# Second graph convolution: the last first-layer round and the sixth group of edge matrices are issued ahead of the pick of the second chosen group

## The chip, the cores and the metric

The kernel runs on one NeuronCore of a Trainium2 chip. Its time is the device time of one execution in microseconds (us). Inside the core five engines run their own instruction streams and meet at semaphores: TensorE (PE in the profile, its weight loads PEld), VectorE (DVE), ScalarE (ACT), GpSimd (POOL) and SyncE (SP, which here issues plain DMAs).

## The reference, cut to what matters

The program is a four-layer graph network on 6250 nodes and 206250 edges that are sorted by target. The change touches the second layer alone, an edge-conditioned convolution. For each edge a small network makes a 16x16 matrix out of six edge features, and the source node's row is multiplied by it:

```
w = jax.nn.relu(efeat @ W1 + b1) @ W2 + b2        # E x 256, hidden width 64
w = w.reshape(E, IN_DIM, OUT_DIM)                 # 16 x 16 for each edge
msg = jnp.einsum('ei,eio->eo', h[src], w)
agg = jax.ops.segment_sum(msg, dst, num_segments=N)
```

## The kernel before, in words

The stage "nnconv" (lines 1408 to 1782) walks over 62 blocks of 26 edge columns, 128 edges to a column. Every engine has its own `step`, and `walk` runs it: the first two and last two blocks unrolled, the others two to a turn of a hardware loop.

For block k the work is this.

- **Source rows.** GpSimd's `gather` (L1500 to 1512) copies 18 columns of row numbers and issues 18 indirect DMAs, one for each column, into one of two buffers `got`. In the first eight blocks `put_quads` adds a few indirect DMAs for a later layer. The other 8 columns are not gathered: they are "chosen" by one-hot matrices in two groups of four columns, g = 0 and 1. For a group, ScalarE (L1635, L1639) and for the second group VectorE too (L1716) build `hot`; TensorE's `summed` (L1558, 14 matmul records) gives candidates in the one PSUM bank `nnconv_acc`; VectorE's `mask` (L1724) keeps the right one as `held`; TensorE's `picked` (L1571, 8 records) sums it into `nnconv_sel`; ScalarE's `moved` (L1617) copies that beside the gathered columns.
- **The edge network.** `hidden` (L1531, 8 records) does the first layer in two rounds, q = 0 and 1, into the same two PSUM banks, so round 1 waits until ScalarE's `rectified` (L1625) has read round 0. `matrices` (L1543, 8 records for g = 0 to 5, four for g = 6) makes the edge matrices of two column pairs in one of two PSUM pairs `nnconv_w`; call g waits until VectorE's `times` of call g-2 has read its buffer.
- **Messages.** VectorE multiplies matrix and source row (`times`, L1740), adds up (`total`, L1748), adds the bias part (L1768) and ends the block with a running sum over the edges (L688). ScalarE stores that (`stored`, L1653), copies the next bias part (`biased`, L1660) and sets flags (L692).

TensorE works on the next block's chosen groups and first layer between this block's edge matrices. Its order within a step is: matrices 0 and 1, picked(next, 0), matrices 2, summed(next, 1), matrices 3, hidden(next, 0), matrices 4, picked(next, 1), matrices 5, hidden(next, 1), matrices 6, summed(after next, 0). VectorE's order is: mask(next, 0); times 0, 1, total 0, 1; times 2, 3, total 2, 3; mask(next, 1); times 4, 5, total 4, 5; its part of `hot`; times 6, total 6; bias, running sum. ScalarE's order, in which "at" is TensorE's next block, is: stored, biased, flagged, moved(at, 0), the first group of `hot` (seven squares and two rectifications), rectified(at, 0), moved(at, 1), rectified(at, 1), the second group of `hot`. Within an engine nothing overtakes: an instruction that waits holds all that follow it. SyncE loads keys two blocks ahead once a block's second mask is done, then edge features once both hidden rounds are done, and writes the running sums out.

Of the kernel before, what the change touches and what calls it, by code (L numbers as in the profile page):

```python
# [104 lines left out]
def gnn_kernel(nc, a, out):  # L105
# [29 lines left out]
    with ctx:  # L135
# [132 lines left out]
        def walk(e, n, step, ch=None, per=0, head=0, tail=2):  # L268

            for k in range(head):  # L270
                step(At(k))
            with e.Fori(0, (n - head - tail) // 2) as i:
                if ch:
                    ch.loop(i, 2 * per)
                step(At(head, i))
                step(At(head + 1, i))
            if ch:
                ch.end((n - head - tail) // 2)
            for k in range(n - tail, n):
                step(At(k))  # L280
# [383 lines left out]
        def turn_wait(e, s, value):  # L664


            e.wait_ge(s, value)
            e.sem_inc(s_turns, 1)
# [741 lines left out]
        with c:  # L1410
# [33 lines left out]
            with nc.Block() as block:  # L1444
# [71 lines left out]
                @block.tensor  # L1516
                def _(e):
                    e.wait_ge(s_w, 16 * (10 + NBLK))
                    e.sem_inc(s_acc, 2)
                    e.sem_inc(s_sel, 2)  # L1520

                    def hidden(at, q):

                        if q == 0:
                            turn_wait(e, s_ef[at.b], at.half(64, 64))

                        turn_wait(e, s_relu, at.of(2 * QT, 2 * q + 2))
                        for half, w in enumerate(WT):
                            for t in range(2):
                                r0 = lane[half][t]  # L1530
                                e.matmul(pt[half][t * H1:(t + 1) * H1, 0:w], W1[r0:r0 + 7, :],  # L1531
                                         ef[at.b].rearrange("k j p -> k (j p)")[r0:r0 + 7, q * w:(q + 1) * w],
                                         start=True, stop=True).then_inc(s_t[half][t], 1)

                    def matrices(at, g):

                        upto = min(2 * g + 2, JJ) * P
                        rounds = 1 if upto <= WT[0] else 3 if upto <= PAIRS[0][1] * P + WT[1] else 4
                        turn_wait(e, s_relu, at.of(2 * QT, rounds + 2))
                        turn_wait(e, s_msg, at.of(NG, g + 1))  # L1540
                        to = pw[(at.b * NG + g) % 2]
                        for j in range(2 * g, min(2 * g + 2, JJ)):
                            mm = [e.matmul(to[:, t * 512 + (j - 2 * g) * 256:t * 512 + (j - 2 * g + 1) * 256],  # L1543
                                           tT[at.b][t * H1:(t + 1) * H1, j * P:(j + 1) * P], W2[t * H1:(t + 1) * H1, :],
                                           start=True, stop=True) for t in range(2)]
                        for t in range(2):
                            mm[t].then_inc(s_edge[t], 1)

                    def summed(at, g):

                        q = (at.b * GN + g) % 2
                        turn_wait(e, s_hot, at.of(GN, g + 1))
                        if BY_ACT[g] < NC:
                            turn_wait(e, s_chosen, at.of(1, 1))
                        turn_wait(e, s_mask, at.of(GN, g + 1))
                        for n in range(NC):
                            for part in range(NEXACT):
                                mm = e.matmul(pacc[:, :],  # L1558
                                              pieces[:, part, n * NBLK:(n + 1) * NBLK, :].rearrange("p b f -> p (b f)"),
                                              hot[q][:, n, :], start=n + part == 0,  # L1560
                                              stop=n == NC - 1 and part == NEXACT - 1)
                        mm.then_inc(s_acc, 1)

                    def picked(at, g):

                        q = (at.b * GN + g) % 2
                        turn_wait(e, s_mask, at.of(GN, g + 2))
                        turn_wait(e, s_moved, at.of(GN, g + 2))
                        for j in range(GW):
                            at_col = q * GW * 2 * D + j * 2 * D  # L1570
                            mm = e.matmul(psel[:, at_col:at_col + 2 * D], held[q][:, j * P:(j + 1) * P], pick2[:, :],  # L1571
                                          start=True, stop=True)
                        mm.then_inc(s_sel, 1)

                    def step(at):
                        nxt = at.plus(1)
                        more = at.k < NB - 1
                        matrices(at, 0)
                        matrices(at, 1)
                        if more:  # L1580
                            picked(nxt, 0)
                        matrices(at, 2)
                        if more:
                            summed(nxt, 1)
                        matrices(at, 3)
                        if more:
                            hidden(nxt, 0)
                        matrices(at, 4)
                        if more:
                            picked(nxt, 1)  # L1590
                        matrices(at, 5)
                        if more:
                            hidden(nxt, 1)
                        matrices(at, 6)
                        if at.k < NB - 2:
                            summed(at.plus(2), 0)

                    for q in range(QT):
                        hidden(At(0), q)
                    for g in range(GN):  # L1600
                        summed(At(0), g)
                        picked(At(0), g)
                    summed(At(1), 0)
                    walk(e, NB, step)

                @block.scalar
                def _(e):
# [4 lines left out]
                    def moved(at, g):  # L1612
                        q = (at.b * GN + g) % 2
                        if g == 0 and at.k >= 2:
                            e.wait_ge(s_run[at.b], at.half(1, 0))
                        e.wait_ge(s_sel, at.of(GN, g + 3))
                        e.copy(got[at.b][:, JN + g * GW:JN + (g + 1) * GW, :].rearrange("p j f -> p (j f)"),  # L1617
                               psel[:, q * GW * 2 * D:(q + 1) * GW * 2 * D]).then_inc(s_moved, 1)

                    def rectified(at, q):  # L1620
                        for half, w in enumerate(WT):
                            c0 = PAIRS[half][0] * P + q * w
                            for t in range(2):
                                e.wait_ge(s_t[half][t], at.of(QT, q + 1))
                            e.activation(tT[at.b][:, c0:c0 + w], pt[half][:, 0:w], ACT.Relu).then_inc(s_relu, 1)  # L1625
# [23 lines left out]
                    def stored(at):  # L1649

                        e.wait_ge(s_run[at.b], at.half(1, 1))
                        e.wait_ge(s_kept[at.b], at.half(1, 1))
                        e.copy(run[at.b][:, :, :], by_edge(runT[at.b][:, :, 1:])).then_inc(s_out, 1)  # L1653

                    def biased(at):

                        for part, (j0, j1, _) in enumerate(PARTS):
                            e.wait_ge(s_got_of[part][at.b], at.half(16 * (j1 - j0), 16 * (j1 - j0)))
                        e.wait_ge(s_moved, at.of(GN, GN + 2))
                        e.copy(bias_part[:, :, :], by_feature(got[at.b][:, :, D:])).then_inc(s_bias, 1)  # L1660

                    def step(at):
                        more = at.k < NB - 1
                        if at.k >= 2:
                            stored(at.plus(-2))
                        biased(at.plus(-1))
                        flagged(at)
                        moved(at, 0)
                        if more:
                            chosen(at.plus(1), 0)  # L1670
                        rectified(at, 0)
                        moved(at, 1)
                        rectified(at, 1)
                        if more:
                            chosen(at.plus(1), 1)

# [761 lines left out]
        with c:  # L2438
# [389 lines left out]
            more = sbl("more", [P, C, T2])  # L2828
# [213 lines left out]
```

## Time and profile before

| | us |
|---|---|
| median of three runs | 8973.12 |
| lowest and highest run | 8966.02, 8974.08 |
| span of the profiled execution, first to last instruction | 8951.1 |
| TensorE busy | 7229.0 (81%) |
| VectorE busy | 7510.0 (84%) |
| ScalarE busy | 4799.3 (54%) |
| GpSimd busy | 6388.3 (71%) |

The profile gives for the profiled execution its span of 8951.1 us; the timed runs lie 14.9 to 23.0 us above that, the median 22.0, since they count what lies around the first and the last instruction. The shares of the table are means over four layers with different limits; the stage of the change takes the stretch from about 1346 to 2921 us and is read from its own rows. "Idle before" is the time in which an engine stood still ahead of an instruction, with what released it; PEclk is the granted TensorE clock, 1.00 for 2.4 GHz and 0.50 for 1.2 GHz.

### The profile page before, as it was taken

To read this page: it belongs to the slowest core of one execution; us is meant where nothing else is said; L and a number is where in the kernel's file an instruction comes from. 1 tells how busy PE (TensorE), PEld (TensorE's weight loads), DVE (VectorE), ACT (ScalarE), POOL (GpSimd) and SP (SyncE) were. 2 spreads that over 40 slices of the span, in tenths; PEclk is the share of its full clock that TensorE was granted. 3 is DMA by queue.
4 is the path that set the end of the run, shared out by engine and by line. 5 is a ranking of instruction groups with operands and counts; after the bars stand their busy time and mean duration, and the time that the engine had idled before them with its cause. 6 is when DMAs were issued, how large, how long until landed. Compare 5 with 4: busy or idle time off the path is not lost. (4 is left out here: it accounts for less than half of the span.)

```text
span 8951.1 us, 135582 instructions
## 1 busy us (share of the span) xinstructions
PE 7229.0 (81%) x35152; PEld 4078.3 (46%) x35152; DVE 7510.0 (84%) x11807; ACT 4799.3 (54%) x7730; POOL 6388.3 (71%) x6335
## 2 busy tenths in 40 slices
PE   3888857888888088888888889488888888888884
PEld 3776744555555055555555555233333333333331
DVE  7999956777777388888888888499999999999997
ACT  5999956666666056556666656233333333333333
POOL 6777767777776577777777777376777777677674
PEclk9899967888887589999999999789999999999997
DMA  4222221121111111111111111122222222222223
GB/s 154 65 64 61 64 40 44 45 45 46 46 45 38 20 28 28 33 28 33 28 31 29 29 32 17 20 65 82 75 75 76 75 82 76 75 76 75 81 77 99
DMA packets 499695, 493.19 MB, mean 55 GB/s; under 512 B 181075, under 2 KB 396906, under 8 KB 498731
## 3 DMA queue, kind: packets, MB, share of 16 engines
q1 hardware_dynamic: 299595, 371.60, 12.5%
q0 software_dynamic: 199904, 119.78, 9.7%
q14 instruction: 171, 1.40, 0.1%
q8 instruction: 25, 0.41, 0.0%
HBM read 240.96 MB, written 249.95 MB: 55 GB/s over the span
## 5 line engine op out<-in xcount | busy, mean ns | idle before, releaser
L2525 POOL DMA_INDIRECT attn_got<-tab,attn_line x1760 | 1925.6, 1094 | 778.7 <-issue 504.4
L1983 POOL DMA_INDIRECT sheaf_got<-tab,sheaf_idx x1612 | 1692.1, 1050 | 489.9 <-issue 474.8
L2578 PE MATMUL attn_q<-attn_X,ident 128*128 128x512 f32 x3520 | 1716.2, 626 | 101.1 <-ACT attn_S L2658 92.5
L2072 PE MATMUL sheaf_acc<-sheaf_hot_hi,sheaf_wide 128*128 128x392 bf16 x6696 | 1350.5, 344 | 282.7 <-DVE sheaf_hot_hi L2275 280.9
L1508 POOL DMA_INDIRECT nnconv_got<-tab,nnconv_idx x1116 | 1081.9, 969 | 400.0 <-issue 320.9
L2578 PEld LDWEIGHTS attn_q<-attn_X,ident 128*128 128x128 f32 x3520 | 651.4, 198 | 1190.6 <-issue 1190.6
L2715 DVE TENSOR_TENSOR attn_T<-attn_w,attn_got 128x1024 f32<-128x1024 f32 x880 | 1054.5, 1220 | 150.4 <-PE attn_w L2569 115.2
L2658 ACT COPY attn_S<-attn_q 128x512 f32<-128x512 f32 x440 | 255.9, 582 | 1530.4 <-PE attn_q L2585 1530.4
L1173 POOL DMA_INDIRECT gcn_got<-tab,gcn_idx x868 | 825.9, 952 | 302.3 <-issue 274.7
L2072 PEld LDWEIGHTS sheaf_acc<-sheaf_hot_hi,sheaf_wide 128*128 128x128 bf16 x6696 | 653.6, 106 | 819.1 <-issue 489.7
L1267 PE MATMUL gcn_acc<-gcn_hot,pieces 128*128 128x512 f32 x2604 | 740.2, 442 | 193.9 <-ACT gcn_hot L1321 126.6
L2569 PE MATMUL attn_w<-src_hi 32*128 32x512 f32 x3520 | 567.1, 715 | 274.7 <-DVE attn_T L2715 273.7
L1197 DVE SCALAR_TENSOR_TENSOR gcn_hot<-gcn_key,key_of,gcn_one 128x512 fp32r<-128x512 f16 x1116 | 750.4, 743 | 4.2 <-DMA gcn_blk<-src_blk 4.2
L1740 DVE TENSOR_TENSOR nnconv_prod<-nnconv_w,nnconv_got 128x1024 f32<-128x1024 f32 x434 | 490.6, 1143 | 268.0 <-PE nnconv_w L1543 267.4
L1267 PEld LDWEIGHTS gcn_acc<-gcn_hot,pieces 128*128 128x128 f32 x2604 | 541.1, 214 | 323.7 <-issue 202.3
L2134 ACT ACTIVATE sheaf_zT<-sheaf_z,sheaf_b 128x832 f32<-128x832 f32 x248 | 223.2, 951 | 721.6 <-PE sheaf_z L2024 721.6
L2072 PE MATMUL sheaf_acc<-sheaf_hot_act,sheaf_wide 128*128 128x392 bf16 x2976 | 607.4, 343 | 0.0
L1543 PE MATMUL nnconv_w<-nnconv_W,nnconv_tT 64*128 64x256 f32 x3224 | 536.5, 461 | 3.5 <-DVE nnconv_prod L1740 3.5
L1558 PE MATMUL nnconv_acc<-nnconv_hot,pieces 128*128 128x512 f32 x1736 | 527.8, 464 | 11.7 <-ACT nnconv_hot L1639 11.7
L2748 DVE SCALAR_TENSOR_TENSOR attn_T<-attn_T,attn_tops 128x1024 f32<-128x1024 f32 x440 | 533.2, 1212 | 0.0
L2755 DVE SCALAR_TENSOR_TENSOR attn_X<-attn_T,attn_X 128x1024 f32<-128x1024 f32 x440 | 527.2, 1220 | 1.3 <-ACT attn_X L2639 1.3
L2275 DVE TENSOR_SCALAR sheaf_hot_hi<-sheaf_number,src_hi 128x784 bf16<-128x784 f16 x1116 | 478.2, 429 | 51.3 <-PE sheaf_acc L2072 32.8
(508 smaller groups left out, 13738.5 us busy)
## 6 DMA issues: line engine op xcount, KB each, us to landing
sums<-attn_S SPq DMA_DIRECT2D x110, 1024.0 KB, 5.2
tops<-attn_S SPq DMA_DIRECT2D x110, 512.0 KB, 3.0
attn_got<-tab,attn_line POOLq DMA_INDIRECT x1760, 2.4
sheaf_got<-tab,sheaf_idx POOLq DMA_INDIRECT x1612, 2.4
gcn_key<-src_key SPq DMA_DIRECT2D x62, 384.0 KB
gcn_blk<-src_blk SPq DMA_DIRECT2D x62, 384.0 KB
nnconv_got<-tab,nnconv_idx POOLq DMA_INDIRECT x1116
nnconv_key<-src_key SPq DMA_DIRECT2D x62, 256.0 KB
```

The lines of the kernel that those rows point to most:

```text
L1173: e.indirect_dma_start(out=got[at.b][:, j, :], out_offset=None, in_=tab[0], in_offset=indices(idx[at.b], j)).then_inc(s_got[at.b], 16)
L1197: hit = e.scalar_tensor_tensor(out=hot[q][:, n, :].rearrange("p (j m) -> p j m", j=GW), in0=key[at.b][:, g, :].rearrange("p (j m) -> p j m ...
L1267: mm = e.matmul(pacc[q][:, :], pieces[:, part, n * NBLK:(n + 1) * NBLK, :].rearrange("p b f -> p (b f)"), hot[q][:, n, :], start=n + part ...
L1508: e.indirect_dma_start(out=got[at.b][:, j, :], out_offset=None, in_=tab[1], in_offset=indices(idx[at.b], j)).then_inc(s_got_of[part][at.b] ...
L1543: mm = [e.matmul(to[:, t * 512 + (j - 2 * g) * 256:t * 512 + (j - 2 * g + 1) * 256], tT[at.b][t * H1:(t + 1) * H1, j * P:(j + 1) * P], W2[ ...
L1983: e.indirect_dma_start(out=got[at.b][:, j, D:D + T2], out_offset=None, in_=tab[2], in_offset=indices(idx[at.b], j)).then_inc(s_got[half][a ...
L2072: mm = e.matmul(pacc[k][:, 0:HH], wide[at.b][half][:, part, col, :], hot[:, k * HH:(k + 1) * HH], start=False, stop=False, skip_group_chec ...
L2525: e.indirect_dma_start(out=got[at.b][:, 4 * q + n, :], out_offset=None, in_=tab[3], in_offset=indices(ids[:, q, n, :], D + 2)).then_inc(s_ ...
L2569: e.matmul(pw[n // 2][:, n % 2 * 512:(n % 2 + 1) * 512], efT[at.b][n * RW:(n + 1) * RW, q, :], Wc[n * RW:(n + 1) * RW, :], start=True, sto ...
L2578: e.matmul(to, ident[:, :], X[:, q, :, n, :], start=n == 0, stop=False)
L2715: e.tensor_tensor(T[at.b][:, q, :, 2 * half:2 * half + 2, :].rearrange("p t n (i o) -> p n t i o", o=D), pw[half].rearrange("p (n t i o) - ...
L2748: e.scalar_tensor_tensor(out=Tb[:, q, 0, :, :], in0=Tb[:, q, 0, :, :], scalar=1.0, in1=ptop[:, q, None, :].to_broadcast([P, 4, CH]), op0=A ...
```

## The change

Two engines' orders are changed, no operation is added or taken away. On TensorE the second group's `picked` moves behind `matrices` 5 and the second round of `hidden`; on ScalarE `moved` of that group moves behind the second round of `rectified`.

```
                         matrices(at, 4)
-                        if more:
-                            picked(nxt, 1)
                         matrices(at, 5)
                         if more:
                             hidden(nxt, 1)
+                            picked(nxt, 1)
                         matrices(at, 6)
...
                         rectified(at, 0)
+                        rectified(at, 1)
                         moved(at, 1)
-                        rectified(at, 1)
```

## Rows read from the trace of the kernel before

**Rows 1.** Busy time by engine over 51 blocks: stretch, its length, engines, PEclk, DMA.

```profile
1646.00:2906.50 1260.50, 1102.93 (x5702) 723.87 (x5703) 994.77 (x1121) 835.94 (x1160) 902.54 (x971) 0.81 0.19 44
```

**Rows 2.** Timeline of VectorE: start, duration, operation; running sums, blocks 9 and 60.

```profile
1642.79 1.08 DVE L688 TENSOR_TENSOR_SCAN nnconv_runT<-nnconv_flags,nnconv_msgT 128x432 f32<-128x432 f32 x1
...
2902.74 1.06 DVE L688 TENSOR_TENSOR_SCAN nnconv_runT<-nnconv_flags,nnconv_msgT 128x432 f32<-128x432 f32 x1
```

**Rows 3.** Groups by line, 1646 to 2906 us: busy, mean ns | idle before, releasers.

```profile
L1740 DVE TENSOR_TENSOR nnconv_prod<-nnconv_w,nnconv_got 128x1024 f32<-128x1024 f32 x308 | 371.3, 1220 | 224.7 <-PE nnconv_w L1543 224.1 <-DVE nnconv_runT L688 0.3
...
L1571 PE MATMUL nnconv_sel<-nnconv_pick,nnconv_held 128*128 128x32 f32 x814 | 130.3, 309 | 155.5 <-DVE nnconv_held L1724 154.6 <-issue 0.4
```

**Rows 4.** Timeline of VectorE, one block; in brackets the idle time and its releaser.

```profile
2139.61 0.75 DVE L1724 SCALAR_TENSOR_TENSOR nnconv_held<-nnconv_blk,blk_of,nnconv_acc 128x512 f32<-128x512 f16 x1 [0.70 <-DVE nnconv_runT L688]
...
2147.47 1.23 DVE L1740 TENSOR_TENSOR nnconv_prod<-nnconv_w,nnconv_got 128x1024 f32<-128x1024 f32 x1 [1.46 <-PE nnconv_w L1543]
...
2150.87 0.73 DVE L1724 SCALAR_TENSOR_TENSOR nnconv_held<-nnconv_blk,blk_of,nnconv_acc 128x512 f32<-128x512 f16 x1
2151.52 1.22 DVE L1740 TENSOR_TENSOR nnconv_prod<-nnconv_w,nnconv_got 128x1024 f32<-128x1024 f32 x1
2154.83 1.23 DVE L1740 TENSOR_TENSOR nnconv_prod<-nnconv_w,nnconv_got 128x1024 f32<-128x1024 f32 x1 [2.09 <-PE nnconv_w L1543]
...
2163.25 0.75 DVE L1724 SCALAR_TENSOR_TENSOR nnconv_held<-nnconv_blk,blk_of,nnconv_acc 128x512 f32<-128x512 f16 x1 [0.31 <-DVE nnconv_runT L688]
```

**Rows 5.** Timeline of TensorE, the end of one block and the next block.

```profile
2126.67 1.89 PE L1571 MATMUL nnconv_sel<-nnconv_pick,nnconv_held 128*128 128x32 f32 x8 [2.64 <-DVE nnconv_held L1724]
2128.49 2.08 PE L1543 MATMUL nnconv_w<-nnconv_W,nnconv_tT 64*128 64x256 f32 x8
...
2133.34 4.87 PE L1558 MATMUL nnconv_acc<-nnconv_hot,pieces 128*128 128x512 f32 x14
...
2142.70 3.53 PE L1558 MATMUL nnconv_acc<-nnconv_hot,pieces 128*128 128x512 f32 x14
...
2147.23 0.97 PE L1531 MATMUL nnconv_t<-nnconv_ef,nnconv_W 7*64 7x448 f32 x8
2148.13 1.13 PE L1543 MATMUL nnconv_w<-nnconv_W,nnconv_tT 64*128 64x256 f32 x8
2151.95 1.05 PE L1571 MATMUL nnconv_sel<-nnconv_pick,nnconv_held 128*128 128x32 f32 x8 [2.69 <-DVE nnconv_held L1724]
```

**Rows 6.** Timeline of ScalarE, the same block.

```profile
2149.56 0.90 ACT L1625 ACTIVATE nnconv_tT<-nnconv_t 128x448 f32<-128x448 f32 x2
...
2156.42 0.93 ACT L1625 ACTIVATE nnconv_tT<-nnconv_t 128x448 f32<-128x448 f32 x2 [3.12 <-PE nnconv_t L1531]
```

**Rows 7.** Busy time by stretches of 2 us; PEclk is third from the end.

```profile
2125.00:2127.00 2.00, 0.33 (x2) 0.36 (x2) 2.00 (x3) 0.25 (x1) 1.39 (x3) 0.77 0.05 8
...
2135.00:2137.00 2.00, 2.00 (x7) 1.59 (x7) 1.84 (x5) 1.97 (x3) 1.53 (x2) 0.67 0.09 19
...
2152.00:2154.00 2.00, 2.00 (x16) 1.74 (x16) 0.74 (x1) 0.27 (x1) 1.57 (x2) 0.85 0.50 96
...
2160.00:2162.00 2.00, 2.00 (x9) 1.38 (x7) 1.68 (x5) 1.82 (x1) 1.70 (x2) 0.95 0.12 16
```

**Rows 8.** The first convolution, where TensorE's dense group follows its stop: timeline, then stretches.

```profile
818.14 5.03 PE L1267 MATMUL gcn_acc<-gcn_hot,pieces 128*128 128x512 f32 x14 [2.48 <-ACT gcn_hot L1321]
...
818.00:820.00 2.00, 1.86 (x6) 1.52 (x7) 2.00 (x4) 1.89 (x7) 1.39 (x3) 0.69 0.12 26
...
822.00:824.00 2.00, 2.00 (x21) 1.83 (x20) 0.79 (x2) 1.97 (x7) 1.61 (x2) 0.95 0.08 8
```

**Rows 9.** Groups of GpSimd: 1400.2 to 1574.6, 1647.5 to 2337.6, 2337.7 to 2858.6 us.

```profile
L1508 POOL DMA_INDIRECT nnconv_got<-tab,nnconv_idx x108 | 104.7, 969 | 36.9 <-issue 30.8 <-POOL nnconv_idx L1502 3.6 <-DVE nnconv_prod L1740 2.4
...
L1508 POOL DMA_INDIRECT nnconv_got<-tab,nnconv_idx x522 | 505.2, 968 | 178.0 <-issue 149.3 <-POOL nnconv_idx L1502 22.0 <-DVE nnconv_prod L1740 6.6
...
L1508 POOL DMA_INDIRECT nnconv_got<-tab,nnconv_idx x378 | 367.6, 972 | 146.1 <-issue 107.9 <-DVE nnconv_prod L1740 35.4 <-POOL nnconv_idx L1502 2.8
```

More of the change, by code:

```diff
@@ L1588, in step @@
                         matrices(at, 4)
-                        if more:
-                            picked(nxt, 1)
                         matrices(at, 5)
@@ L1593, in step @@
                             hidden(nxt, 1)
+                            picked(nxt, 1)
                         matrices(at, 6)
@@ L1671, in step @@
                         rectified(at, 0)
+                        rectified(at, 1)
                         moved(at, 1)
-                        rectified(at, 1)
                         if more:
```

## The prediction

> **What bounds the kernel now.** I read first the busy time by engine over the stage's regular part [rows 1]: TensorE 1103 of 1260 us, VectorE 995, ScalarE 836, GpSimd 903, so nobody is busy throughout, and the granted clock is 0.81, which puts 38% of the time at 1.2 GHz. The block length comes from the running sums that end blocks 9 and 60 [rows 2]: 1259.95 us for 51 blocks, 24.70 us each. The groups by line then show where VectorE stands: 224.1 us in 51 blocks, 4.39 a block, in front of a multiplication that waits for edge matrices. TensorE for its part stands 155.5 us, 3.05 a block, in front of a pick that waits for VectorE's mask [rows 3]. Two engines wait for each other in turn: the block is a loop through both.
>
> The timelines of one block show the loop [rows 4, 5]. Its first mask starts at 2139.61. Multiplication 3 starts 7.86 us later, after 1.46 us of waiting. The second mask starts at 2150.87; only then can TensorE go on with its pick at 2151.95, after standing 2.69 us, and matrices 5 stand behind that pick. Multiplication 4 starts at 2151.52 and multiplication 5, which wants matrices 5, at 2154.83, after 2.09 us of waiting. The next block's first mask follows at 2163.25, 8.42 us after multiplication 5.
>
> The clock by stretches [rows 7] adds what a stop does. In the block before, 0.77 over 2125 to 2127 and 0.67 over 2135 to 2137 put 1.2 GHz from about 2126.1 to 2136.3, 10.2 us, around the restart at 2126.67 that followed a 2.64 us stop [rows 5]. In this block 0.85 and 0.95 put it from about 2153.4 to 2160.2, 6.8 us, beginning 1.4 us after the restart. The mean agrees: 38% of 24.70 is 9.4 us a block.
>
> Last I looked for what stands right behind this loop. From 1647.5 to 2337.6 GpSimd's gathers, 18 a block, run on: 522 of them are 29 blocks, 23.80 us each, and of their 178.0 us idle 149.3 are put down to issue, 22.0 to its own column of row numbers and only 6.6 to VectorE [rows 9]. From 2337.7 on 35.4 us are put down to VectorE, and 378 gathers, 21 blocks, take 24.81 us each: GpSimd has run its two buffers ahead and is held up. So the gathers alone can't do a block in under 23.80 us.
>
> **The change part by part.** *Matrices 5 ahead of the pick (TensorE).* What they need is there: their first-layer chunk came a block ago, and multiplication 3, whose buffer they overwrite, started at 2147.47 and lasted 1.23, while matrices 4 end at 2149.26 [rows 4, 5]. They would run from 2149.3 to 2150.3 instead of behind the pick. Multiplication 5 then follows multiplication 4 directly, at some 2152.7 (duration 1.22, from 2151.52) and not at 2154.83. That takes 2.1 us out of this block. Over all blocks the wait is 4.39, of which some 1.5 lies at multiplication 3, so I take 2.9 us. With nothing late elsewhere a block would last 24.70 - 2.9 = 21.8 us.
>
> *The second hidden round ahead of the pick.* It waits for ScalarE's first rectification, which ends at 2149.56 + 0.90 = 2150.46 [rows 6], 0.2 us after matrices 5. It takes 0.9 us (2147.23 to the next start at 2148.13, [rows 5]) and ends at about 2151.5; the mask lets the pick start at 2151.95 as before. Queued behind the hidden round on TensorE are the pick, matrices 6 and the next dense group (the 14 records of `summed`), and VectorE waits for none of them before multiplication 6, which has two sums and its part of the one-hot in front of it. So this new wait can grow by some 2 us, an estimate, before it costs anything. I take nothing; the bounds are 0 and, if ScalarE comes 5 us late, the 2.9 us again.
>
> *ScalarE's order.* In this block it stood 3.12 us in front of the second rectification [rows 6], because that hidden round came behind the pick. Now this rectification comes first and the pick's copy behind it, each as soon as TensorE is through. Behind the copy stand the second one-hot group and the store of the running sum; both come earlier than now. The copy is next needed by the following block's picks and multiplications. SyncE's loads wait for the same mask and for a hidden round that ends earlier, and serve blocks that come two later; GpSimd's queue isn't touched. Nothing for all of these, covered by what TensorE and VectorE do meanwhile; without that cover at most the copy's wait, 0.3.
>
> *Where the stop goes.* TensorE's 3.05 us of standing are not lost, they move. After the pick (2151.95 to about 2152.9) come matrices 6, some 0.6, the dense group, 3.5 at 2.4 GHz, and two calls of matrices, 1.07 each, to about 2159.2. The next first mask starts 2.1 us sooner, at 2161.1, and its pick 1.08 later (as from 2150.87 to 2151.95), at 2162.2. That is a stop of 3.0 us in front of the first pick; of today's 3.05 only some 0.4 can lie there, since the second pick has 2.64 and 2.69. Each of these two stops brought the clock down, so I let the new one do it too. Then the first pick, matrices 2 and the dense group behind them run at 1.2 GHz, and multiplication 3 waits for exactly these.
>
> What that gives back: if the clock falls before the restart, the pick takes 1.89 instead of 1.05, a call of matrices 2.08 instead of 1.13, and the dense group 4.87 instead of 3.53, as in the block at 2126 where the clock came back 3.0 us into it [rows 5, 7]: 3.1 us. If it falls 1.4 us after the restart, as in the block shown, the pick and half of the matrices go free: 1.8. The third case is in the first convolution: a dense group right after a 2.48 us stop meets 1.2 GHz from about 818.8 to 822.2 [rows 8], 3.4 us, 1.7 lost at most, and with part of such a spell in the stop or past the group I put 1.0. Here the dense group comes after two short bundles, not after four (2126.67 to 2133.34) as now, so spells should be shorter than 9.4 us. The mean of the three is 2.0, my value. The bounds are 0 (no fall) and 4.6: 3.0 us at 1.2 GHz did 1.66 us of the group's work (4.87 - 3.0 = 1.87 were left of 3.53), so the whole of it would take 6.4, 2.8 more, beside 0.84 and 0.95.
>
> The Trainium skill (TensorE: Matmul & The Clock Gate, section "Why this matters for your kernels") asks for no idle gap above about 3 us between bursts of matmuls. By that rule today's 2.69 us stop costs no clock, and the change makes one of 3.0 that sits on the edge. The trace disagrees on the first half: the clock falls at stops of 2.64 us. If the new stop stayed on the rule's good side, nothing would be given back and the time would be that of the first rival below.
>
> *The sum.* 21.8 + 2.0 = 23.8 us for the loop of VectorE and TensorE, against 23.80 for the gathers. With two limits so near, one or the other is late in some blocks (the two shown differ by 2 us), and the two buffers even out most of it: I add 0.1, 23.9. For 51 blocks that is 51 x (24.70 - 23.9) = 41 us. For the first nine blocks I count nothing: in blocks 2 to 7 the gathers need 174.4 / 6 = 29.1 us a block, with the later layer's puts between them [rows 9], so what VectorE gains there it waits for at block 8 or 9; the bounds are 0 and 9 x 0.8 = 7. The last block has no pick. Taking off 1 us for small new waits, 40 us: the profiled span goes from 8951.1 to 8911, and the median of the runs, 22.0 above that span, from 8973.1 to 8933.
>
> **The rivals.** *The gathers alone bind.* The clock does better, the loop falls clearly below 23.80, and GpSimd sets the block. For it: the loop's two numbers are as good as equal, and GpSimd is held up from 2337.7 on already. Against it: the stop of 3.0 us. 51 x 0.90 = 46: 8927. ScalarE's bias copy then waits for gathers, and TensorE stands at the hidden round instead of at a pick.
>
> *The stop only moves.* 2.6 to 2.9 us are given back, most spells beginning before the restart, or ScalarE comes late for the hidden round. For it: the same length of stop in front of the same kind of pick, and at 2126 the clock did fall first. Against it: the dense group comes sooner. Blocks of 24.4 to 24.7, 0 to 15 us gained: 8965.
>
> *Slower: first pick, matrices 2 and the whole dense group at 1.2 GHz in every block.* 4.6 us given back, 26.4 a block, 51 x 1.7 = 87 us: 9060. It decides at 2.9 given back, where gain and loss meet. For it: a spell of 10.2 us that begins 0.6 before the restart covers all three. Against it: the clock came back 3.0 us into the dense group at 2136.3, and 4.1 into it in the first convolution.
>
> **How the numbers follow.** Two medians of this kernel can't be told apart below about 0.2%, 18 us. Forecast (blocks of 23.7 to 24.2, 8920 to 8948): 0.52. Gathers alone: 0.26. The stop only moves: 0.14. Slower: 0.08. Faster by over 0.2% holds the first two, 0.78; within 0.2% the third, 0.14; slower 0.08. The time is the forecast's, 8933 us. The range begins at 8918, the gathers' 8927 less the first blocks' 7 and a little of the runs' own spread, and reaches up to the third case, 8964; the slower case and the third's upper end are left out.
>
> **What would show it.** Right: multiplication 5 follows multiplication 4 without a wait; multiplication 3 waits some 3.5 us; TensorE's stop of about 3 us stands in front of the first pick or of the hidden round, and the second pick hardly waits; blocks of 23.8 to 24.0; GpSimd is no longer held up by VectorE. Wrong: blocks of 24.5 or more with 1.2 GHz through the second dense group, or a wait that stays at multiplication 5.

## The result and the profile after

| | before | after |
|---|---|---|
| median of the runs, us (4 each) | 8970.73 | 8911.97 |
| lowest and highest run | 8966.02, 8974.08 | 8910.58, 8916.18 |
| span of the profiled execution | 8951.1 | 8908.9 |
| time of that execution | 8952.8 (span + 1.7) | 8910.58 |

The ratio of the times is 0.9941, with a 95% interval of 0.9927 to 0.9955. The span fell by 42.2 us (40 were predicted), the median by 58.8, and the time lies 6 us under the predicted range. Times and spans of single executions settle a point that the text before the result had wrong: in every execution of every kernel below, a run's time is its own span plus 1.7 us (1.67 to 1.78). The 1.7 under "before" is taken from these.

The stage after, by engine (stretch, its length, engines, PEclk, DMA), from the running sum of block 9 to that of block 60; it answers to [rows 1]:

```profile
1645.90:2859.80 1213.90, 1038.87 (x5720) 718.27 (x5718) 993.92 (x1120) 839.19 (x1159) 900.77 (x970) 0.86 0.18 46
```

VectorE, ScalarE and GpSimd are as busy as before. TensorE is busy 64 us less, and its granted clock rose from 0.81 to 0.86. The running sums that end blocks 9 and 60 (timeline of VectorE, as [rows 2]):

```profile
1644.87 1.06 DVE L688 TENSOR_TENSOR_SCAN nnconv_runT<-nnconv_flags,nnconv_msgT 128x432 f32<-128x432 f32 x1
...
2858.71 1.06 DVE L688 TENSOR_TENSOR_SCAN nnconv_runT<-nnconv_flags,nnconv_msgT 128x432 f32<-128x432 f32 x1
```

1213.84 us for 51 blocks are 23.80 each, against 24.70. That is 46.1 us. The first nine blocks gave 2.1 back (block 9 ends at 1644.87, not 1642.79), and the rest of the program was 1.8 longer in this execution: 42.2.

The groups by line of the same stretch (busy, mean ns | idle before, with releasers), beside [rows 3]. Line numbers behind the moved `picked` are one lower than before:

```profile
L1739 DVE TENSOR_TENSOR nnconv_prod<-nnconv_w,nnconv_got 128x1024 f32<-128x1024 f32 x306 | 364.1, 1217 | 114.8 <-PE nnconv_w L1543 114.6
L1571 PE MATMUL nnconv_sel<-nnconv_pick,nnconv_held 128*128 128x32 f32 x816 | 142.5, 326 | 20.5 <-DVE nnconv_held L1723 20.4 <-issue 0.2
L1531 PE MATMUL nnconv_t<-nnconv_ef,nnconv_W 7*64 7x448 f32 x408 | 112.1, 623 | 150.9 <-ACT nnconv_tT L1624 150.8
L1723 DVE SCALAR_TENSOR_TENSOR nnconv_held<-nnconv_blk,blk_of,nnconv_acc 128x512 f32<-128x512 f16 x102 | 75.7, 742 | 57.4 <-PE nnconv_acc L1558 52.5 <-DVE nnconv_runT L688 5.0
L1659 ACT COPY nnconv_bias_part<-nnconv_got 128x416 f32<-128x416 f32 x51 | 49.3, 966 | 215.3 <-DMA nnconv_got<-tab,nnconv_idx 215.3
L1739 DVE TENSOR_TENSOR nnconv_prod<-nnconv_w,nnconv_got 128x512 f32<-128x512 f32 x51 | 35.1, 688 | 31.7 <-PE nnconv_w L1543 31.1
```

The last row is multiplication 6, which is half as wide. In the kernel before it did not wait (same view, 1646 to 2906 us):

```profile
L1740 DVE TENSOR_TENSOR nnconv_prod<-nnconv_w,nnconv_got 128x512 f32<-128x512 f32 x51 | 34.7, 681 | 0.0
```

VectorE's waits for edge matrices fell from 4.39 to 2.25 us a block at multiplications 0 to 5, and 0.61 came up at multiplication 6. TensorE hardly waits at a pick any more; it stands 2.96 us a block at the second hidden round, for ScalarE. And ScalarE stands 4.2 us a block in front of its bias copy, for gathers. The gathers themselves, over 29 and over 21 blocks (1650.4 to 2341.6, 2341.7 to 2840.9 us), beside the last two of [rows 9]:

```profile
L1508 POOL DMA_INDIRECT nnconv_got<-tab,nnconv_idx x523 | 508.0, 971 | 178.3 <-issue 148.5 <-DVE nnconv_prod L1739 20.3 <-POOL nnconv_idx L1502 9.6
...
L1508 POOL DMA_INDIRECT nnconv_got<-tab,nnconv_idx x379 | 366.7, 968 | 129.1 <-issue 108.5 <-DVE nnconv_prod L1739 16.8 <-POOL nnconv_idx L1502 3.8
```

691.2 / 29 = 23.83 and 499.2 / 21 = 23.77 us a block: the same pace from end to end, where before the second stretch took 24.81. What is still put down to VectorE are pauses of at most 1.0 us that go with the copy of row numbers.

One block shows how the engines hang together. VectorE (timeline, idle time in brackets), as [rows 4]:

```profile
2624.36 0.75 DVE L1723 SCALAR_TENSOR_TENSOR nnconv_held<-nnconv_blk,blk_of,nnconv_acc 128x512 f32<-128x512 f16 x1 [1.57 <-PE nnconv_acc L1558]
...
2633.02 1.23 DVE L1739 TENSOR_TENSOR nnconv_prod<-nnconv_w,nnconv_got 128x1024 f32<-128x1024 f32 x1 [1.76 <-PE nnconv_w L1543]
...
2636.42 0.73 DVE L1723 SCALAR_TENSOR_TENSOR nnconv_held<-nnconv_blk,blk_of,nnconv_acc 128x512 f32<-128x512 f16 x1
2637.07 2.35 DVE L1739 TENSOR_TENSOR nnconv_prod<-nnconv_w,nnconv_got 128x1024 f32<-128x1024 f32 x2
```

TensorE, as [rows 5]:

```profile
2628.25 3.53 PE L1558 MATMUL nnconv_acc<-nnconv_hot,pieces 128*128 128x512 f32 x14
...
2633.68 2.00 PE L1543 MATMUL nnconv_w<-nnconv_W,nnconv_tT 64*128 64x256 f32 x16
2639.14 0.97 PE L1531 MATMUL nnconv_t<-nnconv_ef,nnconv_W 7*64 7x448 f32 x8 [3.47 <-ACT nnconv_tT L1624]
2640.04 1.81 PE L1571 MATMUL nnconv_sel<-nnconv_pick,nnconv_held 128*128 128x32 f32 x8
...
2642.94 5.38 PE L1558 MATMUL nnconv_acc<-nnconv_hot,pieces 128*128 128x512 f32 x14
```

ScalarE, as [rows 6]:

```profile
2628.97 0.97 ACT L1659 COPY nnconv_bias_part<-nnconv_got 128x416 f32<-128x416 f32 x1 [5.07 <-DMA nnconv_got<-tab,nnconv_idx]
...
2638.11 0.89 ACT L1624 ACTIVATE nnconv_tT<-nnconv_t 128x448 f32<-128x448 f32 x2
```

Multiplications 4 and 5 stand in one record of two (2637.07): no wait between them. Read the other way round, the block begins at the gathers. They land for the bias copy at 2628.97, after ScalarE has stood for 5.07 us. The one-hot work behind it on ScalarE ends at 2638.11, the rectification at 2639.00, and only then can TensorE's hidden round go on at 2639.14. The hidden round still runs at 2.4 GHz (0.97 us); the pick and what follows it run at 1.2 GHz, as the clock by stretches shows (PEclk third from the end, as [rows 7]):

```profile
2638.50:2640.50 2.00, 1.36 (x11) 0.70 (x11) 2.00 (x3) 0.79 (x3) 1.55 (x2) 0.92 0.75 239
2640.50:2642.50 2.00, 2.00 (x11) 1.72 (x10) 2.00 (x5) 1.25 (x4) 1.39 (x3) 0.50 0.24 62
```

The dense group at 2642.94 therefore takes 5.38 us, not 3.53, and the next block's first mask waits for such a group (1.57 in the block shown, 52.5 / 51 = 1.03 on the mean).

### The profile page after: what moved, and what is told of

It reads as the page before. It is cut to its first block and busy times, and to the rows that moved or that the text cites. A ratio compares the mean times of both kernels' runs of the same rounds, so it can differ in the third digit from the quotient of the medians.

```text
span 8908.9 us, 135582 instructions
## 1 busy us (share of the span) xinstructions
PE 7159.9 (80%) x35152; PEld 4074.4 (46%) x35152; DVE 7506.5 (84%) x11807; ACT 4804.9 (54%) x7730; POOL 6381.3 (72%) x6335
## 5 line engine op out<-in xcount | busy, mean ns | idle before, releaser
L1358 ACT ACTIVATE gcn_apart<-iota_f,src_lo 128x128 f32<-128x128 f32 x1612 | 491.3, 391 | 0.0
```

## The experiments

Theory: matrices 5 ahead of the pick take VectorE's wait at multiplication 5 away, and the block then ends where the gathers or the changed loop end, both near 23.8 us. Rivals: that the hidden round's place does it; that the stop only moves; that the gathers are no bound. All medians below are of runs beside the kernel before on the same chip.

**The kernel before, once more.** No edit. It asks what the 22.0 us between the profiled span and the median were.

> The kernel before, unchanged, profiled once more. The changed kernel's span fell by 42.2 us (8951.1 to 8908.9), its median by 58.8. Theory A: the profiled execution of before was some 17 us shorter than the executions that were timed, because its blocks of the second convolution took 24.70 us and others take 25.0; then the times lie some 2 us above their own spans, as those of the changed kernel do (1.7), the spans here lie between 8950 and 8972, and the stage takes 1575 to 1595 us. Rival B: 22 us lie around the span in every execution of before; then a time here of 8970 goes with a span of 8950 in the same execution.

Median 8961.42 (8957.8 to 8978.5, 11 runs), ratio 1.0001 [0.9992, 1.001]. Its profiled execution has a span of 8975.1 and a time of 8976.83. So the same kernel's profiled span came out 24.0 us above the 8951.1 of the first profile, and 3 us above the 8950 to 8972 that theory A gave; the 1.7 us between time and span are as it said. The running sums of the two executions, then the third layer's matmuls in both (minimum, median and maximum ns, first and last start), first the execution of [rows 1]:

```profile
L688 DVE TENSOR_TENSOR_SCAN nnconv_runT<-nnconv_flags,nnconv_msgT x62: 1057/1058/1081, 1420.7 to 2919.9; 128x432 f32<-128x432 f32 x62
...
L2072 PE MATMUL sheaf_acc<-sheaf_hot_hi,sheaf_wide x6696: 326/329/534, 3174.4 to 5702.4; 128*128 128x392 bf16 x197
```

and the one taken again, first these two rows, then the stage by engine as in [rows 1]:

```profile
L688 DVE TENSOR_TENSOR_SCAN nnconv_runT<-nnconv_flags,nnconv_msgT x62: 1057/1062/1124, 1419.9 to 2935.8; 128x432 f32<-128x432 f32 x62
...
L2072 PE MATMUL sheaf_acc<-sheaf_hot_hi,sheaf_wide x6696: 326/329/534, 3190.3 to 5726.3; 128*128 128x392 bf16 x197
```

```profile
1644.00:2919.70 1275.70, 1114.98 (x5708) 731.83 (x5706) 994.75 (x1119) 835.72 (x1159) 900.43 (x971) 0.80 0.17 44
```

Of the 24.0 us, 16.7 lie in this stage (1499.2 against 1515.9 from first to last sum, blocks of 25.01 against 24.70) and 8.0 in the third layer (2528.0 against 2536.0); the rest of the program was 0.7 shorter. The last fence shows VectorE and ScalarE as busy as in [rows 1] and TensorE 12 us busier at a clock of 0.80: in this pair the longer execution is the one with more time at 1.2 GHz. The 22.0 us were not time around the instructions.

**The changed kernel, once more.** No edit.

> The changed kernel, unchanged, profiled once more. Theory (GpSimd's gathers set the block): 51 blocks of 23.8 us again, GpSimd not held up by VectorE, 8908 to 8916 us, and the runs spread less than those of before. Rival (the loop through VectorE and TensorE sets the block at about the same length by chance): blocks spread over 23.5 to 24.3 from run to run, 8900 to 8935.

Median 8916.11 (8912.27 to 8924.44), ratio 0.9951 [0.9937, 0.9965], profiled span 8913.8, blocks of 23.88 us (sums of blocks 9 and 60 at 1643.27 and 2861.36). The result stands, but its size is 46.7 us here, and 45.9 in the comparison further below, not 58.8: the four runs of the kernel before in the first comparison lay high (8966.02 to 8974.08), where 15 beside this one have a median of 8962.78.

**Matrices 5 alone.**

```
                         matrices(at, 4)
-                        if more:
-                            picked(nxt, 1)
                         matrices(at, 5)
                         if more:
+                            picked(nxt, 1)
                             hidden(nxt, 1)
```

> One part alone: matrices 5 ahead of the pick, the hidden round behind it as before, ScalarE's order as before. Theory: multiplication 5 no longer waits, the loop falls under 23.8 and the gathers set the block, 8908 to 8920 us. Rival (the hidden round ahead of the pick is needed too, because ScalarE must wait for the pick before it rectifies): blocks of 24.2 and more, 8935 us or more.

Median 8919.22 (8915.08 to 8924.07), ratio 0.9952 [0.9938, 0.9965], the same as the whole change within its spread. This one edit carries the gain. VectorE's wait at the multiplications (groups by line, 1660 to 2740 us) is 92.9 us for 272 of them, 2.05 for the six of a block:

```profile
L1739 DVE TENSOR_TENSOR nnconv_prod<-nnconv_w,nnconv_got 128x1024 f32<-128x1024 f32 x272 | 323.8, 1218 | 93.1 <-PE nnconv_w L1543 92.9
```

**The hidden round and ScalarE's order alone.**

```
                         matrices(at, 4)
                         if more:
+                            hidden(nxt, 1)
                             picked(nxt, 1)
                         matrices(at, 5)
-                        if more:
-                            hidden(nxt, 1)
```

> The other part alone: the hidden round ahead of the pick and ScalarE's new order, but matrices 5 still behind the pick. Theory: multiplication 5 waits for the pick as before, so blocks of 24.7 or more, not faster than before, 8965 us or more. Rival (most of the gain comes from the rectification that is no longer behind the pick): blocks of 23.8 to 24.2, 8910 to 8935 us.

Median 9111.16 (9101.89 to 9115.63), ratio 1.0166 [1.0152, 1.018]: 148 us slower, with blocks of 27.28 us (sums of blocks 9 and 60 at 1665.25 and 3056.44). VectorE's wait (groups by line, 1646 to 3029 us, 303 multiplications or 50.5 blocks), one block of TensorE, and two stretches of 2 us of it:

```profile
L1739 DVE TENSOR_TENSOR nnconv_prod<-nnconv_w,nnconv_got 128x1024 f32<-128x1024 f32 x303 | 365.2, 1219 | 355.6 <-PE nnconv_w L1543 355.6
```

```profile
2185.95 1.89 PE L1571 MATMUL nnconv_sel<-nnconv_pick,nnconv_held 128*128 128x32 f32 x8 [2.73 <-DVE nnconv_held L1723]
...
2189.77 4.67 PE L1558 MATMUL nnconv_acc<-nnconv_hot,pieces 128*128 128x512 f32 x14
...
2200.11 1.89 PE L1571 MATMUL nnconv_sel<-nnconv_pick,nnconv_held 128*128 128x32 f32 x8 [1.53 <-DVE nnconv_held L1723]
```

```profile
2188.00:2190.00 2.00, 2.00 (x9) 1.18 (x10) 2.00 (x2) 2.00 (x5) 0.99 (x2) 0.50 0.00 0
...
2202.00:2204.00 2.00, 2.00 (x10) 1.65 (x12) 0.00 (x0) 1.97 (x4) 1.39 (x3) 0.50 0.71 243
```

VectorE waits 355.6 / 50.5 = 7.04 us a block for matrices, where it was 4.39. In the block shown both picks come at 1.2 GHz, 1.89 each, and so does what follows each: matrices 2 and the first part of the dense group, and matrices 5. Over blocks 10 to 60 the first pick takes more than 1.4 us, where 1.05 is its time at 2.4 GHz, in 29 of 51 blocks and the second in 49. This is the mechanism of the prediction's slower rival in part, met where matrices 5 still stand behind the pick: the dense group behind the first pick takes 4.79 us on the mean and 5.08 at most, not the 6.4 of that rival.

**Two gathers fewer in each of two parts of `got`.** 14 gathers a block, not 18; the four columns left out are zero, so their messages are missing. Three kernels: before, after, and matrices 5 alone. Without the gathers' bound, the block is the loop of VectorE, TensorE and ScalarE. The edit is cut: the waits for gathers count 14 as well, and GpSimd starts once VectorE has set both buffers to zero.

```
+            LESS = (2, 2, 0)
...
-                            for j in range(j0, j1):
+                            for j in range(j0 + LESS[part], j1):
```

> The kernel before with 14 gathers a block instead of 18: four source columns stay zero, so messages of those columns are missing. It takes some 5 us a block from GpSimd. Theory: before is set by the loop of VectorE and TensorE, not by the gathers, so blocks of 24.7 to 25.0 as before and 8950 to 8975 us. Rival (gathers already share in the block of before): blocks of 24.3 or less, 8940 us or less.

> The changed kernel with 14 gathers a block, four columns left zero. This shows the changed loop alone, which the prediction put at 21.8 + 2.0 = 23.8 us and the changed kernel hides behind gathers of 23.8. Theory (2.0 us are given back to the clock): blocks of 23.5 to 24.0, and nearly the changed kernel's time, 8895 to 8915 us. Rival (nothing is given back, gathers alone bind): blocks of 21.8 to 22.5, 8810 to 8850 us.

> Only matrices 5 ahead of the pick, with 14 gathers a block, four columns left zero. With 18 gathers this order took the changed kernel's time. Theory: there the gathers hid the difference between the two orders; with the hidden round behind the pick TensorE has work in the time of its stop, the stop in front of the first pick is shorter, and the loop is shorter than the changed kernel's: blocks of 22.3 to 23.0, 8825 to 8870 us. Rival (both orders have the same loop): blocks within 0.2 us of the changed kernel with 14 gathers.

Medians 8960.84, 8879.45 and 8799.37; ratios 1.0001 [0.9992, 1.0011], 0.9914 [0.9899, 0.9929] and 0.9817 [0.9804, 0.9831]. For the kernel before, the whole change and matrices 5 alone, in this order: the same 51 blocks by engine, and the waits in them (groups by line).

```profile
1645.30:2914.60 1269.30, 1111.36 (x5712) 729.67 (x5708) 992.64 (x1120) 835.18 (x1159) 680.02 (x750) 0.81 0.15 41
```

```profile
L1746 DVE TENSOR_TENSOR nnconv_prod<-nnconv_w,nnconv_got 128x1024 f32<-128x1024 f32 x306 | 368.6, 1219 | 234.7 <-PE nnconv_w L1546 234.3
```

```profile
1635.40:2836.20 1200.80, 1036.85 (x5698) 719.89 (x5698) 985.92 (x1120) 840.70 (x1159) 687.83 (x750) 0.86 0.16 43
```

```profile
L1745 DVE TENSOR_TENSOR nnconv_prod<-nnconv_w,nnconv_got 128x1024 f32<-128x1024 f32 x306 | 363.7, 1216 | 173.0 <-PE nnconv_w L1546 173.0
L1574 PE MATMUL nnconv_sel<-nnconv_pick,nnconv_held 128*128 128x32 f32 x816 | 124.6, 301 | 160.9 <-DVE nnconv_held L1728 160.9
```

```profile
1619.00:2753.00 1134.00, 1004.50 (x5706) 689.74 (x5702) 987.73 (x1120) 836.38 (x1159) 700.52 (x752) 0.88 0.17 46
```

```profile
L1745 DVE TENSOR_TENSOR nnconv_prod<-nnconv_w,nnconv_got 128x1024 f32<-128x1024 f32 x306 | 363.8, 1217 | 104.4 <-PE nnconv_w L1546 103.7
```

Blocks of 24.89, 23.54 and 22.24 us; waits of 4.59, 3.39 and 2.03. The kernel before is not bound by gathers. The whole change's own loop is 23.54, and at 18 gathers the block is 23.80: the gathers set it. Matrices 5 alone would leave a loop of 22.24, 1.3 shorter than the whole change's; with 18 gathers none of that is seen. Two expectations missed on the low side: 8879.45, where 8895 to 8915 stood, and 8799.37, where 8825 to 8870 stood. The first span lies 32.1 us under the changed kernel's: 13.1 in the 51 blocks, 10.5 because block 9 ends earlier (the first nine blocks, too, were waiting for gathers), and 8.4 behind the last block, where executions of one kernel differ by as much (the 8.0 in the third layer above).

**Twelve constant matmuls in the stop before the second pick**, on the kernel before with 14 gathers. It asks whether the stop costs by the clock that it brings down. The three lines are cut from a function of their own.

```
                         matrices(at, 4)
                         if more:
+                            turn_wait(e, s_msg, at.of(NG, 6))
+                            for _ in range(12):
+                                e.matmul(pw[(at.b * NG + 5) % 2][:, 0:P], ones, iota_f, ...)
                             picked(nxt, 1)
```

> The kernel before with 14 gathers a block, four columns left zero, and 12 matmuls of constants, 128x128 each, put into TensorE's stop in front of the second pick, into the PSUM pair that matrices 5 overwrite next. No order is changed. Theory (a good part of the wait at multiplication 5 is the low clock after the stop): the clock stays at 1.00 there, multiplication 5 waits some 1.5 us instead of 2.9, blocks 1.0 to 1.5 us shorter than with 14 gathers alone. Rival (the low clock costs VectorE nothing, only the order does): blocks as with 14 gathers alone, or longer by what the constants delay the pick.

Median 9008.85 (9004.9 to 9010.27), ratio 1.0054 [1.004, 1.0068], and 48 us above the same kernel without the fill; blocks of 1304.8 / 51 = 25.58, 0.7 longer where 1.0 to 1.5 less were expected. One block in the timeline of TensorE, then of VectorE, then two stretches of it:

```profile
2140.61 1.05 PE L1580 MATMUL nnconv_sel<-nnconv_pick,nnconv_held 128*128 128x32 f32 x8 [2.81 <-DVE nnconv_held L1736]
...
2150.77 2.94 PE L1556 MATMUL nnconv_w<-iota_f,ones 128*128 128x128 f32 x24
2153.55 0.98 PE L1580 MATMUL nnconv_sel<-nnconv_pick,nnconv_held 128*128 128x32 f32 x8
```

```profile
2149.05 1.22 DVE L1753 TENSOR_TENSOR nnconv_prod<-nnconv_w,nnconv_got 128x1024 f32<-128x1024 f32 x1 [3.09 <-PE nnconv_w L1546]
...
2155.83 1.22 DVE L1753 TENSOR_TENSOR nnconv_prod<-nnconv_w,nnconv_got 128x1024 f32<-128x1024 f32 x1 [1.52 <-PE nnconv_w L1546]
```

```profile
2142.00:2144.00 2.00, 2.00 (x9) 1.19 (x8) 2.00 (x3) 2.00 (x4) 0.64 (x1) 0.50 0.00 1
...
2152.00:2154.00 2.00, 2.00 (x21) 2.00 (x20) 2.00 (x3) 0.00 (x0) 1.39 (x3) 1.00 0.07 11
```

At its own place the fill did what was asked: no stop, a clock of 1.00, a wait at multiplication 5 of 1.52 instead of 2.91 (means of the 51 blocks). But the stop came up in front of the first pick (2.81 in the block shown, 3.01 on the mean), the clock fell behind it, and multiplication 3 waits 3.79 instead of 1.64. The same means for the kernels that gathers do not bind, from the timelines of TensorE and VectorE, blocks 10 to 60, in us:

| | stop at first pick | stop at second pick | dense group behind first pick | wait, multiplication 3 | wait, multiplication 5 | block |
|---|---|---|---|---|---|---|
| before, 18 gathers | 0.41 | 2.65 | 3.55 | 1.56 | 2.81 | 24.70 |
| before, 14 | 0.42 | 2.66 | 3.60 | 1.64 | 2.91 | 24.89 |
| whole change, 14 | 2.32 | 0.83 | 4.64 | 3.39 | 0.0 | 23.54 |
| matrices 5 alone, 14 | 0.71 | 1.78 | 3.90 | 2.00 | 0.0 | 22.24 |
| before with fill, 14 | 3.01 | 0.0 | 4.49 | 3.79 | 1.52 | 25.58 |
| hidden round alone, 18 | 2.98 | 1.54 | 4.79 | 3.74 | 3.24 | 27.28 |

Whatever fills the stop at the second pick, the constants or the hidden round, opens one at the first; the dense group behind that one slows down, and multiplication 3 pays. In this loop a stop that is filled on one side opens on the other, and where it stands decides what it costs.

**Matrices 5 alone, with the later layer's quad rows spread out.** If gathers bind, the indirect DMAs among them in the first eight blocks should be worth moving. Twelve of 29 go behind the last gather. Beside it, matrices 5 alone and the whole change again.

```
-            return NPUT if k <= 1 else C - 4 * (NHEAD_PUT - k)
+            return NPUT if k <= 1 else min(NPUT + 2 + 3 * (k - 1), C - LATE_PUT)
...
+                    put_quads(e, C - LATE_PUT, C)
```

> Matrices 5 alone ahead of the pick, 18 gathers, and 12 of the 29 quad-row puts that stood between the gathers of blocks 1 to 7 moved behind the last gather, where GpSimd stands still for 16.0 us (2864.3 to 2880.3 in the changed kernel). Theory: if GpSimd's queue sets the whole stage, each put that leaves it is worth its 1.29 us (1006 ns and 0.30 of issue): 12 x 1.29 = 15 us, less what the first blocks can't use because VectorE is not ahead there, so 6 to 15 us under the same order without the move. Rival (the gathers bind only on average, VectorE and TensorE absorb a shift of the queue): no difference beyond 3 us.

> Matrices 5 alone ahead of the pick, 18 gathers, puts where they were: the one to which the kernel with late puts is compared on the same chip. 44 to 50 us under before, as on the other chip. No theory parts from another here, it is the base.

> The changed kernel beside the same order with matrices 5 alone, on one chip. Theory: both are held by gathers of 23.8 us a block, within 6 us of each other. Rival: the hidden round ahead of the pick has a gain or a price of its own, more than 6 us.

Medians 8904.24 (8900.27 to 8920.28), 8922.81 (8917.57 to 8928.25) and 8917.99 (8901.68 to 8922.98); ratios 0.9935 [0.9922, 0.9949], 0.9957 [0.9943, 0.997] and 0.9945 [0.9931, 0.996]. The two without the spreading can't be told apart, and matrices 5 alone lie 41.1 us under the kernel before, a little less than the 44 to 50 expected. The spread one has the lowest median of all kernels with 18 gathers, 18.6 us under matrices 5 alone where 6 to 15 were expected, but its runs overlap those of both others, so that it beats them is likely, not shown. Its running sums (first and last start, as above) and, in the timeline of GpSimd, the first work of the next stage:

```profile
L689 DVE TENSOR_TENSOR_SCAN nnconv_runT<-nnconv_flags,nnconv_msgT x62: 1057/1058/1079, 1422.1 to 2866.8; 128x432 f32<-128x432 f32 x62
```

```profile
2876.07 0.49 POOL L875 IOTA sums_edge_i<- 128x440 int32 x1 [3.59 <-ACTq L728]
```

and the same work after matrices 5 alone:

```profile
2887.29 0.49 POOL L874 IOTA sums_edge_i<- 128x440 int32 x1 [14.70 <-ACTq L727]
```

The sums end 16 us earlier (1444.7 us from first to last; 1461.0 in each of the two others), and the next stage starts 11.2 earlier, as the rows moved behind the walk fill what was idle time there. The profiled execution does not keep it: it is the slowest of the five (8920.28), its third layer's matmuls take 2544.0 us (3126.3 to 5670.3) against 2532.3 after matrices 5 alone, and the two spans are equal, 8918.5 and 8918.2. Whether the moved rows cost that or the executions differ there by themselves is open.

## Why the prediction was right in its mechanism and wrong in its time

**Right: what is taken away.** Multiplication 5 follows 4 without a wait. The wait that it priced at 2.9 us stood at 2.81. With 18 gathers matrices 5 alone brought all of the gain, and in its loop without the gathers' bound (22.24 against 24.89) 2.65 of the predicted 2.9 us show.

**Nearly right: the stop moves and gives something back.** The prediction put the changed loop at 23.8, with 3.5 us of waiting at multiplication 3 and a stop of 3.0 at the first pick. With 14 gathers the loop is 23.54, the wait 3.39, and TensorE stands 160.9 / 51 = 3.15 at its picks, 2.32 of it at the first. With 18 gathers, where ScalarE waits for them, multiplication 3 waits 1.93. Of 2.9 us, 1.55 came back (24.89 - 2.9 + 1.55 = 23.54), not 2.0.

**Wrong, but without effect here: the hidden round and ScalarE's order at nothing.** Matrices 5 alone give back 0.25 of the 2.9 us; the other 1.3 come with these two parts, which fill the second stop and open the one at the first pick. The gathers at 23.80 hide it in the changed kernel.

**The rival was right on what binds.** The forecast had the loop late by turns (23.9); the first rival, the gathers alone, was at 23.80, and 23.80 was measured. Its picture is in the rows after: ScalarE's bias copy waits for gathers (4.2 us a block) and TensorE stands at the hidden round (2.96). The two cases lay 6 us apart, and 46.1 - 2.1 - 1.8 = 42.2 us ended between them: that first blocks gain nothing was nearly right; they lost 2.1 in this execution.

**Wrong: the last step, "the median of the runs, 22.0 above that span".** It took the 22.0 us for time around the instructions, which the changed kernel would keep. The runs show 1.7 around them. The other 20.3 were the distance between one execution and the median of three others: the profiled one, at 8952.8, was as short as the shortest of the 26 runs of this kernel beside and in the first experiment (8952.68 to 8978.5). With the right term the prediction's own sum gives 8911 + 1.7 = 8912.7, and 8911.97 was measured. That it fits to a microsecond is luck in part: the loop was 0.26 a block shorter than forecast and the gathers covered it, the 41 us of the sum were 46.1, the first blocks and the rest took 3.9 back where the sum had 1, and the same kernel's median is 8916.11 and 8917.99 in the later comparisons. The three runs known beforehand (8966 to 8974) and a profile at 8951 already spoke for it: runs that far above the span, and 8 us from each other, might have been executions that differ.

**Also wrong in the weighing:** the slower rival had 0.08, at 9060, and needed 2.9 us given back. Its mechanism exists in part (9111 with half of the change); that matrices 5 moved along with the hidden round kept it away from multiplication 5. At multiplication 3 it never came whole: with 14 gathers the first pick of the changed kernel took more than 1.4 us in 21 of 51 blocks, and no dense group more than 5.09 us.

The rule of the Trainium skill that the prediction weighed (TensorE: Matmul & The Clock Gate, section "Why this matters for your kernels": no idle gap above about 3 us between bursts of matmuls) fits the 3.47 us stop after the change, behind which the clock fell. It does not fit stops of 2.73 and 2.81 us above, behind which rows at 0.50 stand as well.

## What to carry to other kernels

A wait between two engines in a loop is worth what is left when the next bound takes over: here 2.65 us of wait bought 0.9 a block, because the gathers stood at 23.80, and cutting what binds next (four gathers of 18) made matrices 5 alone worth 159 us and not 44. When filling or moving a stop, ask what it lands in front of: matmuls that nobody awaits soon, or the one operand that the other engine needs. And compare a predicted span with a span: a profiled execution is one draw, and its distance to the median of timed runs is spread until two runs with their own spans show otherwise.

## What the runs showed of the hardware that was not expected

- One kernel's executions differed by up to 26 us (8952.68 to 8978.5). In two profiles, with the same busy times on VectorE and ScalarE in the stage, 16.7 of 24.0 us lay in its 62 blocks, each with a stop of TensorE of some 2.65 us at the second pick, at mean clocks of 0.81 and 0.80.
- 1.2 GHz came without a long stop, too. In the changed kernel with 14 gathers, one dense group took 4.97 us at a granted clock down to 0.50 (2146 to 2148), behind stops of only 0.49 and 0.32 us. What preceded it was a hidden round of 0.97, a pick of 1.05 and half a call of matrices; the last longer stop, 1.59 us, had ended 13 us before, and the clock stood at 1.00 from then on until the fall at some 2145.2. The timeline of TensorE and one stretch:

```profile
2142.48 0.97 PE L1534 MATMUL nnconv_t<-nnconv_ef,nnconv_W 7*64 7x448 f32 x8 [0.49 <-ACT nnconv_tT L1627]
2143.76 1.05 PE L1574 MATMUL nnconv_sel<-nnconv_pick,nnconv_held 128*128 128x32 f32 x8 [0.32 <-DVE nnconv_held L1728]
...
2145.47 4.97 PE L1561 MATMUL nnconv_acc<-nnconv_hot,pieces 128*128 128x512 f32 x14
```

```profile
2146.00:2148.00 2.00, 2.00 (x6) 1.55 (x5) 2.00 (x3) 1.97 (x4) 1.39 (x3) 0.50 0.60 198
```
